# The row scale of a block's FFN output on ScalarE, its modulation row on GpSimd

**Profiler page.** One profiled execution on the slowest core, in us unless ns is written; L12 is line 12 of the kernel. 1 busy time (PEld: TensorE's weight loads), 2 busy tenths in 40 slices (PEclk: granted clock), 3 DMA queues, 4 the chain that ended last, 5 costly groups with the idle time before them and its releaser, 6 DMA issues.

```text
span 1616.4 us, 21991 instructions
## 1 busy us (share of the span) xinstructions
PE 1488.5 (92%) x6674; PEld 1153.1 (71%) x6674; DVE 1266.7 (78%) x1998; ACT 858.6 (53%) x1452; POOL 720.5 (45%) x795
## 2 busy tenths in 40 slices
PE   6786399999999999999999999999999989898997
PEld 2343278777777878777777878777777777777785
DVE  2336477988888797988888797989888797979764
ACT  3462636555564746555564746555564454555543
POOL 3102334453635454453634454453535354545454
PEclk9998599999999999999999999999999999999999
DMA  7414120222323040322313040322312121212010
GB/s 197 137 59 147 53 78 27 87 96 72 112 59 117 20 149 21 105 86 72 111 59 121 18 149 21 112 78 72 112 59 99 41 90 40 98 33 100 25 53 26
DMA packets 79263, 129.85 MB, mean 80 GB/s; under 512 B 15773, under 2 KB 17693, under 8 KB 79145
## 3 DMA queue, kind: packets, MB, share of 16 engines
q1 hardware_dynamic: 79144, 128.45, 24.6%
HBM read 78.08 MB, written 50.34 MB: 79 GB/s over the span
## 4 chain that ended last, share of the span: by engine, by line
PE 65%; DVE 10%; issue 10%; ACT 2%; POOL 0%; DVEq 0%; POOLq 0%; ACTq 0%
PE y_ps L1280 8%; PE y_ps L1282 8%; PE y_ps L1281 8%; PE bank L1267 5%; PE up_ps L1267 5%; PE gate_ps L1267 5%; PE bank L1268 5%; PE up_ps L1268 5%; PE gate_ps L1268 5%; PE bank L1215 3%; DVE gate_sum L1001 3%; DVE chan_p L952 3%; PE bank L1220 2%; PE bank L1238 2%; DVE up_sum L1001 2%
## 5 line engine op out<-in xcount | busy, mean ns | idle before, releaser
L540 POOL TENSOR_TENSOR up_sum<-up_sum,gate_sum 128x512 f32<-128x512 f32 x176 | 264.5, 1503 | 357.3 <-ACT gate_sum L712 357.0
L547 POOL TENSOR_TENSOR h<-up_sum,h 128x512 fp32r<-128x512 f32 x176 | 230.1, 1307 | 143.0 <-ACT h L718 143.0
L1280 PE MATMUL y_ps<-dn_w,h 128*128 128x512 f32 x704 | 276.2, 392 | 2.6 <-POOL h L547 1.2
L1282 PE MATMUL y_ps<-dn_w,h 128*128 128x512 f32 x704 | 275.5, 391 | 0.0
L1281 PE MATMUL y_ps<-dn_w,h 128*128 128x512 f32 x704 | 275.1, 391 | 0.0
L712 ACT ACTIVATE gate_sum<-gate_sum 128x512 f32<-128x512 f32 x176 | 110.8, 630 | 277.0 <-DVE gate_sum L1001 276.2
L1267 PE MATMUL gate_ps<-ffn_x,gu_w 128*128 128x512 f32 x470 | 191.8, 408 | 7.2 <-DVE gate_sum L1001 4.8
L1267 PE MATMUL up_ps<-ffn_x,gu_w 128*128 128x512 f32 x469 | 190.9, 407 | 7.5 <-DVE gate_sum L1001 5.5
L1267 PE MATMUL bank<-ffn_x,gu_w 128*128 128x512 f32 x469 | 191.3, 408 | 6.6 <-DVE gate_sum L1001 4.4
L1001 DVE SCALAR_TENSOR_TENSOR gate_sum<-bank,gu_scale,gate_sum 128x512 f32<-128x512 f32 x176 | 131.2, 745 | 72.9 <-PE bank L1268 72.6
L718 ACT ACTIVATE h<-up_sum 128x512 fp32r<-128x512 f32 x176 | 111.1, 631 | 138.0 <-POOL up_sum L540 137.8
(11 more groups left out here) (135 smaller groups left out, 2764.5 us busy)
## 6 DMA issues: line engine op xcount, KB each, us to landing
rows<-in_L_attn_u_dram SPq DMA_DIRECT2D x64, 256.0 KB, 3.9
ug_scratch<-ugo SPq DMA_DIRECT2D x64, 256.0 KB, 2.4
chan_p<-ug_scratch SPq DMA_DIRECT2D x64, 256.0 KB, 3.2
xb<-in_L_attn_u_dram SPq DMA_DIRECT2D x64, 256.0 KB, 3.7
xnew_scratch<-xb SPq DMA_DIRECT2D x64, 256.0 KB, 2.0
xb<-xnew_scratch SPq DMA_DIRECT2D x32, 256.0 KB, 4.6
fin<-xnew_scratch SPq DMA_DIRECT2D x32, 256.0 KB, 4.9
out_dram<-xb SPq DMA_DIRECT2D x32, 256.0 KB, 2.0
```

What stands on the lines that cost most here:

```text
L540: nc.gpsimd.tensor_tensor(Tu[:, q % 2, :], Tu[:, q % 2, :], Tg[:, q % 2, :], ALU.mult).then_inc(S_["h_ok"], 1)
L547: nc.gpsimd.tensor_tensor(H2[:, q % 2, :], Tu[:, q % 2, :], H1[:, q % 2, :].bitcast(F32), ALU.subtract).then_inc(S_["h2_ok"], 1)
L1280: nc.tensor.matmul(yps[s][:, :], H1[:, q % 2, rows_], V1[:, i, :], start=(i == 0), stop=False)
L1282: nc.tensor.matmul(yps[s][:, :], H2[:, q % 2, rows_], V1[:, i, :], start=False, stop=(i == NCH - 1)).then_inc(S_["d_mm"], 1)
```

**Starting point.**

| what | before |
|---|---|
| time, median of 3 runs | 1625.05 us (1624.34 to 1625.38) |
| the profiled execution's own time | 1619.29 us |
| its span | 1616.4 us |
| PE busy | 1488.5 us (92%) |
| DVE busy | 1266.7 us (78%) |
| ACT busy | 858.6 us (53%) |
| POOL busy | 720.5 us (45%) |
| mean granted TensorE clock | 0.976 |

**Reference program.**

```python
h = _layernorm(x) * (1 + cb) + sb
...
gate, up = gate_up[..., :I], gate_up[..., I:]
h = silu(gate) * up
y = einsum('bsi,hi->bsh', h, w_down)
rms = sqrt(mean(y * y, axis=-1, keepdims=True) + EPS)
x = x + gb * (y / rms)          # gb: one row of 512 per batch
```

**Modification.**

`final` moves from VectorE to ScalarE: it copies a bank from PSUM to `rows` with the row scale alone, and frees the bank. The product with `gb_rows` becomes a GpSimd operation in `add_out`, in place on `rows`, ahead of the sum, with a semaphore of its own (`y_gain`); the load of the next batch's `gb_rows` waits for that one. In ScalarE's order the calls stand behind the second `gate_tanh` of chunk 1 (sub-blocks 0 and 1), behind the fourth square of chunk 2 (sub-block 2), and behind the split of chunk 2 (sub-block 3).

```diff
             def load_gb(bt):
-                    sp.wait_ge(S_["y_used"], 4 * TPB * bt)
+                    sp.wait_ge(S_["y_gain"], 4 * TPB * bt)
...
             def add_out(n, s):                                  # GpSimd
+                if s == 0:
+                    pool.wait_ge(S_["gb_in"], 16 * (n // TPB) + 16)
+                pool.wait_ge(S_["y_used"], 4 * n + s + 1)
+                nc.gpsimd.tensor_tensor(rows[:, s, :], rows[:, s, :], gbB[:, :], ALU.mult).then_inc(S_["y_gain"], 1)
                 pool.wait_ge(fin_in[s], 16 * n + 16)
-                pool.wait_ge(S_["y_used"], 4 * n + s + 1)
+                pool.wait_ge(S_["y_gain"], 4 * n + s + 1)
                 nc.gpsimd.tensor_tensor(fin[s], rows[:, s, :], fin[s], ALU.add).then_inc(S_["out_ok"], 1)
...
+            def final(n, s):                                    # ScalarE
+                act.wait_ge(S_["rms_ok"], 4 * n + s + 1)
+                nc.scalar.activation(rows[:, s, :], yps[s][:, :], ACT.Copy,
+                                     scale=rms[:, 1, s:s + 1]).then_inc(S_["y_used"], 1)
...
                     if n and i == 2:                            # ScalarE's step
                         square(n - 1, 3)
+                        final(n - 1, 2)
...
                         gate_tanh(m, 2 * i + 1, apb)
+                    if n and i == 1:
+                        final(n - 1, 0)
+                        final(n - 1, 1)
+                    if n and i == 2:
+                        final(n - 1, 3)
...
             for s in range(NSUB):
                 square(NT - 1, s)
+            for s in range(NSUB):
+                final(NT - 1, s)
...
-            def final(n, s):                                    # VectorE
-
-                if s == 0:
-                    dve.wait_ge(S_["gb_in"], 16 * (n // TPB) + 16)
-                dve.wait_ge(S_["rms_ok"], 4 * n + s + 1)
-                nc.vector.scalar_tensor_tensor(out=rows[:, s, :], in0=yps[s][:, :], scalar=rms[:, 1, s:s + 1],
-                                               in1=gbB[:, :], op0=ALU.mult, op1=ALU.mult
-                                               ).then_inc(S_["y_used"], 1)
```

More of the change, by code:

```diff
@@ L162, in adaln_block_kernel @@
             x1_ok x2_ok grp_mm ev_a ev_v silu_ok h_ok h1_ok h2_ok d_mm
-            sq_ok rms_a rms_ok y_used out_ok gb_in
+            sq_ok rms_a rms_ok y_used y_gain out_ok gb_in
         """.split()}
@@ L1126, in step @@
                             u_total(m)
-                    if n and i == 2:
-                        final(n - 1, 2)
                     if with_p and i in (4, 5):
@@ L1136, in step @@
                     add_parts(q, 2)
[L1137 to L1141, removed]
                     if with_p and i == 0:
@@ L1180, in _ @@
                 step(n, n % TPB, n // TPB)
-            for s in range(NSUB):
-                final(NT - 1, s)
         @block.tensor
```

**Outcome.** Change in run time: +1.2%.

| what | before | after |
|---|---|---|
| time, median | 1625.22 us (1624.34 to 1626.07, 4 runs) | 1642.86 us (1641.09 to 1646.02, 4 runs) |
| ratio | 1 | 1.012 (95%: 1.0107 to 1.0133) |
| the profiled execution's own time | 1619.29 us | 1641.09 us |
| its span | 1616.4 us | 1639.3 us |
| mean granted TensorE clock | 0.976 | 0.971 |

A forecast was written before the change was run, and what follows sets the result against it. The prediction took the loop as bound by TensorE, busy 92% of the span, its longest wait on chan_p; 1625 + 5.2 at the end + 3 in the loop = 1633 us, range 1623 to 1643.

The forecast's parts named there:

- The direction, slower: Whole kernel: slower by over 0.2%, chance 0.67; faster by over 0.2% had 0.16, within 0.2% 0.17.
- The likeliest case, 1633 us: Whole kernel: 1625 us plus 5.2 us at the end plus 3 us in the loop.
- The end: After the last step, without overlap: GpSimd does eight operations instead of four, 4 x 1.29 = 5.2 us more.
- the loop's term, 3 us in all: Loop: down projection stalls on GpSimd's late split, 0.2 to 0.5 us per step, 3 to 7 us; the sum took 3.
- The delay on GpSimd: GpSimd's order: four products ahead of L540 start it 5 to 6 us later; the split ends near 789, not 783.43.
- The win: Loop: the fourth eviction leaves VectorE ahead of chan_p, at most 0.66 us in each of 15 steps, 10 us.
- contention: VectorE's two chan_p pairs beside busy GpSimd: some 0.4 us more for each, eating most of the win.
- The strongest way to the other side: Loop: contention does not grow, GpSimd's delay stays within slack, chan_p 0.66 us earlier every step: 1625 - 10 + 5 = 1620 us.
- the first three evictions: VectorE's FFN-output evictions, 0.74 us each: removing these three wins nothing, as VectorE soon waits for TensorE there anyway.

**Why the prediction was right in its direction and wrong in its size.**

The main cause: the products on GpSimd, four in each step, which delay GpSimd's splits in the loop (a split makes the low part of `h`, and TensorE's down projection reads it) and lengthen the end. With the product added to the untouched kernel before, and nothing moved to ScalarE, the time was 1645.4 us against 1623.3; with ScalarE's copies and no product it was 1619.3 us. In the profiled executions the loop adds 13.8 us and the end 5.6 us.

- The direction, slower, was right, and the 1642.9 us lie at the very top of the forecast range (1623 to 1643 us). The likeliest case, 1633 us, had less than half of the loss.
- The end was forecast at 5.2 us: eight GpSimd operations in place of four, with nothing to hide them. It measured 5.6 us; each sum waits some 0.15 us for its product, which the sum of durations had left out. With the end alone put back the kernel took 1638.3 us.
- The step that failed is the loop's term, 3 us in all. The prediction had 0.2 to 0.5 us of stall per step at one down projection, 3 to 7 us by its own count, of which the sum took the least. It measured about 1.0 us in most steps with gate work, 13.8 us in the profiled loop. The mechanism was the one forecast: the products stand in GpSimd's order ahead of the operation that the next split needs, and the split, done 5.3 us ahead of its reader before, ended 799.58 us into the trace with its reader starting at 799.72. The delay on GpSimd was sized right, too: from the start of the last row scale to the end of that split it took 14.9 us before and 20.8 us after (768.50 to 783.43 us and 778.75 to 799.58 us), 5.9 us more where 5 to 6 were forecast. Moving the fourth product and its sum behind that split, with the same work, brought the time to 1635.4 us and this wait to nothing.
- Too small was what TensorE loses by it. At that reader TensorE is idle for 0.29 us by the row, but the matmul starts 0.68 us after the one ahead of it (799.04 to 799.72), where matmuls otherwise follow each other by 0.23 us, so it loses 0.45 us there; a step with gate work becomes 0.62 us longer between the down projections of chunks 4 and 5. And the prediction had one split, where there were two: the split that the down projection of chunk 3 reads stands behind the first product and its sum, and TensorE waits 0.30 us for it (at 783.68). With ScalarE's copies alone TensorE is 0.41 us ahead at this place and does not wait; with the product it is 0.04 us behind the kernel before.
- By steps the 13.8 us are 8.5 us in eight steps of 1.0 to 1.3 us each, 2.5 us in step 3, where TensorE's clock fell for 3.4 us (told below), 0.9 and 0.6 us in steps 7 and 11, 0.1 us in steps 12 to 14 together, and 1.25 us in the last, step 15, where no wait for `chan_p` comes ahead of the late split and TensorE waits 1.60 us for it.
- The win was forecast as at most 0.66 us in each of 15 steps, mostly eaten by contention, some 0.4 us more for each of VectorE's two pairs of operations on `chan_p` (work behind the scan of the next step). The pairs went from 2.44 and 2.43 us to 3.02 and 2.72 us. The win would have been eaten even without the product: with the copies alone VectorE reached the first pair earlier, met GpSimd's add there, took 2.83 us, and a step with gate work was as long as before. The strongest way to the other side, 1620 us with `chan_p` 0.66 us earlier in every step, therefore missed a second condition: by these rows it needed GpSimd idle at the earlier place.
- That the first three evictions lie where VectorE soon waits for TensorE held in the steps with gate work. In steps 12 to 14 it did not: TensorE had waited 0.66 us for a bank behind the first two, and in the last four steps the change is 0.7 to 1.0 us ahead by chunk 3, which the splits and the pairs take back (in the last step more than that).
- Part of what stays with the fourth product moved, 0.43 us per step, is read from the rows: TensorE still waits 0.29 us for the split in chunk 3, while its wait for `chan_p` grew only from 1.22 to 1.30 us. What is not settled is how much of the lateness of the splits in chunks 3 and 4 comes from the order and how much from operations that take longer beside VectorE's pairs, as no run took the overlap away by itself.

In the kernel before, three pairs in the loop have GpSimd idle at their start (in steps 3, 7 and 11); each takes 1.41 us. One of them:

```profile
865.82 1.41 DVE L952 SCALAR_TENSOR_TENSOR chan_p<-y_out,coef,chan_p 128x512 f32<-128x512 f32 x2 [0.89 <-ACT chan_p L682]
866.89 1.49 POOL L540 TENSOR_TENSOR up_sum<-up_sum,gate_sum 128x512 f32<-128x512 f32 x1 [3.28 <-ACT gate_sum L712]
```

The Trainium skill, "SBUF — State Buffer", section "Who interferes with whom", says that a VectorE instruction with two SBUF inputs contends with a GpSimd instruction that reads SBUF, and that such contention is an exclusive lock. The rows agree in that both sides grow: a pair from 1.41 us to 2.44 us beside L540 and to 3.02 us in the changed kernel, GpSimd's operations from 1.29 to as much as 1.75 us. VectorE's evictions of the projections out of PSUM kept their mean of 0.74 to 0.75 us. How busy GpSimd is does not set the growth alone: in the kernel with the product added, the first pair of a step took 2.44 us with GpSimd at work for 2.35 us of it, and in the changed kernel it took 3.02 us with GpSimd at work for 2.92 us.

**What to carry to other kernels.**

An engine that is 45% busy may have no room at the place where work is put: look at the few operations behind the insertion point in that engine's own order, find who reads them, and compare the whole chain (added work, gaps between dependent operations, and the longer durations beside another engine) with the slack to that reader. If the chain is longer than the slack by little, moving a piece of the added work behind the operation that is read can win part of it back: here 7.4 of the 19.5 us. Count every such operation behind the insertion point, not the last alone, and take the loss from start to start on the waiting engine, as the idle time in a row showed only a part of it here (0.29 of 0.45 us). Time taken off a second engine counts only if what follows on it does not run into something else by coming earlier.

**What the runs showed of the hardware.**

TensorE's granted clock, always full in the loop of the profiled execution before, fell to half for one stretch in the changed kernel's loop. The windows of the changed kernel (columns: PE, PEld, DVE, ACT, POOL busy, granted clock, DMA share, GB/s):

```profile
508.00:512.00 4.00, 1.86 (x9) 1.24 (x8) 2.90 (x7) 2.96 (x5) 3.03 (x3) 1.00 0.25 94
...
516.00:520.00 4.00, 2.10 (x13) 1.51 (x11) 3.47 (x3) 1.71 (x3) 3.86 (x3) 1.00 0.32 123
520.00:524.00 4.00, 4.00 (x14) 3.16 (x13) 2.85 (x5) 0.63 (x1) 3.12 (x3) 0.57 0.64 201
```

This is step 3, the last of a batch, where TensorE waited 2.14 us for ScalarE and 1.90 us for `chan_p` (1.53 and 1.66 us before). Behind the second wait matmuls start every 0.43 us instead of 0.23 us, the lower of the two levels, 1.2 GHz, for 3.4 us by the mean of the window, (1 - 0.57) x 4 / 0.5. The step lost 2.5 us, where the next of its kind, without the drop, lost 0.9 us; so a drop cost about 1.6 us. Nor do waits of this length always bring a drop: in step 7 of the same execution TensorE waited 2.14 and 1.85 us at the same places, and the clock stayed full. With the fourth product moved one chunk later there were three such stretches in the profiled loop, with the product added to the kernel before two, with the end put back two, with the copies alone none. They are part of the loop's loss, and a likely reason why the changed kernel's four runs spread over 5 us (mean granted clock 0.971 in the shortest, 0.967 in the longest).
